# Two experts' 64-row down-products, each in one half of the array, instead of two products padded with zero rows

## The chip, the cores and the metric

The kernel runs on one core of a Trainium2 chip. The metric is the time of one execution in device microseconds (us). The five engines that the profile shows are TensorE (PE, with its weight loads as PEld), VectorE (DVE), ScalarE (ACT), GpSimd (POOL) and SyncE (SP); each runs its own instruction stream, and the streams meet at semaphores.

## What is computed

Two layers follow each other on an activation of 4 x 256 tokens with 256 features. The change touches only the second layer's mixture of experts: 64 experts, 6 of them for each of the 1024 tokens, at most 192 tokens for one expert, and 176 inner features in each expert.

```
x = x + s * g                               # layer 0: linear attention times a gated FFN
xn = layernorm(x)
s = attention_1(xn)
# the mixture of experts, E = 64, D = 256, F = 176, C = 192 slots for each expert
buf[e, pos] = xn[token]                     # the tokens that chose expert e, in order
g = einsum('ecd,efd->ecf', buf, w_gate)
u = einsum('ecd,efd->ecf', buf, w_up)
eo = einsum('ecf,edf->ecd', silu(g) * u, w_down)     # the down-projection
y[token] += eo[e, pos] * weight
out = x + s * silu(y + shared_expert(xn))
```

## The kernel before

After layer 0 and the attention of layer 1, the tokens' rows are scattered by expert into a DRAM tensor (`slots`). Then the expert loop runs: 32 pairs of experts, 8 turns of 4 pairs (`turns`, line 344; the last turn is written out, since it writes to another region). Each engine has its own copy of the loop (`body`), and every step stands in an if/else on the expert's size (`by_size`, line 374): an expert with more than 128 tokens has a *rest* of up to 64 slots, computed as well, and others haven't. The sizes are read from memory into a register on each engine (`full_of`, line 365).

For a pair, TensorE does the following in this order.

- Gate and up products of the first expert, then of the second (line 952): three column blocks of 112, 128 and 112 weight columns, each over two blocks of input features. A float32 product shows in the trace as two MATMUL records, each with its own weight load; below such a record is called a pass.
- The transposes of the next pair's slots (line 864).
- The down-projection (lines 962 to 974). The 176 inner features are cut into `FA` = 112 and `FC` = 64. For the first expert and then for the second, and in each for its 128 main slots and then for its rest: a product over 112 rows (`ha`, line 970; here called *a*) and a product over 128 rows (`hc`, line 971; here called *c*) that accumulates into the same output.

Both experts' 64-row weights lie above each other in one 128-row tile (`rdc`): the first expert's in partitions 0 to 63, the second's in 64 to 127. Product *c* of one expert uses all 128 rows: `hc` of that expert holds its activations in its own half and zeros in the other (written once before the loop, lines 1331 and 1332), so the other expert's weights are multiplied by zero. In a pair without rests the passes are a0 a0 c0 c0 a1 a1 c1 c1, with the number of the expert.

Around it: ScalarE takes the gates through silu (line 721), VectorE multiplies by the up products into `hc` (line 1345) and `ha` (line 1348) and raises `s_he`, for which the down-projection of that expert waits. Before the pair's first down product TensorE also waits for `s_ya`, which ScalarE raises when it has weighed the previous pair's outputs. When an expert's down-projection is done, `s_de` rises: ScalarE weighs the output out of PSUM (line 732), GpSimd scatters it to DRAM by an indirect DMA (line 569), and once both experts are done SyncE loads the weights of the pair four further on into the same buffers.

After the loop, the parts of all tokens are loaded back (line 485) and summed on TensorE (lines 984 and 988) and VectorE; those of the last two pairs come from a region of their own (`late`).

Of the kernel before, what the change touches and what calls it, by code (L numbers as in the profile page):

```python
# [17 lines left out]
P = 128  # L18
# [9 lines left out]
B, S, D = 4, 256, 256  # L28
# [31 lines left out]
FA = 112  # L60
FC = F - FA
# [27 lines left out]
def program(nc, x_d, wqkv_d, wout_d, lut_d, guidx_d, didx_d, wq_d, wk_d, wv_d, wo_d,  # L89
            gate_d, wgu_d, wda_d, wdc_d, shg_d, shu_d, shd_d, out_d, stage=2):  # L90
    ctx = ExitStack()
    with ctx:
# [3 lines left out]
        def sem(name):  # L96
            return ctx.enter_context(nc.semaphore(name))

        ps = ctx.enter_context(nc.psum_tensor("ps", [P, 8, 512], F32))
# [38 lines left out]
        hc = H[:, 4096:4096 + 768].rearrange("p (b e n) -> p b e n", b=2, e=2)  # L138
# [21 lines left out]
        ha = L[:, 0:768].rearrange("p (b e n) -> p b e n", b=2, e=2)  # L160
# [4 lines left out]
        rda = [ring[:, u, 1408:1920].rearrange("p (e d) -> p e d", e=2) for u in range(UNROLL)]  # L165
        rdc = [ring[:, u, 1920:2176] for u in range(UNROLL)]
# [112 lines left out]
        s_ue = sem("s_ue")  # L279
        s_se = sem("s_se")  # L280
        s_he = sem("s_he")
        s_de = sem("s_de")
        s_ya = sem("s_ya")
        s_add = [[sem(f"s_add{b}{e}") for e in range(2)] for b in range(UNROLL)]
        s_more = [[sem(f"s_more{b}{e}") for e in range(2)] for b in range(UNROLL)]
# [86 lines left out]
        def by_size(eng, full, step):  # L372

            with eng.If(full):
                step(P, REST)
            with eng.Else():
                step(P, 0)
# [12 lines left out]
        def _(sp):  # L390
# [77 lines left out]
            def body(q, turn, last):  # L468
                for u in range(UNROLL):
                    if not last:  # L470

                        sp.wait_ge(s_te, 2 * q + (2 * u + 2))
                        sp.wait_ge(s_meta, 2 * q + (2 * u + 2))
                        load_slots(q + (u + UNROLL), u, full_of(sp, q + (u + UNROLL)))
                        sp.wait_ge(s_de, 2 * q + (2 * u + 2))
                        load_weights(q + (u + UNROLL), u)

            turns(sp, body)
# [127 lines left out]
        def _(act):  # L606
# [24 lines left out]
            for j, (f, hf) in enumerate(GU):  # L631
                m = fsize(f)
# [43 lines left out]
            for j, (kind, n) in enumerate(JOBS):  # L676
# [12 lines left out]
                elif kind == "score":  # L689
# [5 lines left out]
                    if n == B - 1:  # L695
                        for i, (f, hf) in enumerate(GU1):
                            m = fssize(f)
# [4 lines left out]
                elif kind in ("mixed", "shared"):  # L702
                    out = mixed if kind == "mixed" else shared
# [5 lines left out]
            def body(q, turn, last):  # L709
                full = full_of(act, q)  # L710
                for u in range(UNROLL):
                    b = u % 2
                    if u < UNROLL - 1 or not last:
                        next_full = full_of(act, q + (u + 1))
                    for e in range(2):
                        def silus(first, rest):
                            n = first + rest
                            act.wait_ge(s_gue, 2 * q + (2 * u + e + 1))

                            gates = ps[0:FA, 2 + 2 * e, 0:2 * CAP].rearrange("p (j n) -> p j n", j=2)  # L720
                            act.activation(sg[0:FA, b, e, :, 0:n], gates[:, :, 0:n], ACT.Silu).then_inc(s_se, 1)  # L721

                        by_size(act, full[e], silus)
                    if u < UNROLL - 1 or not last:
                        take_slots(1 - b, 2 * q + (2 * u + 3), next_full[0])
                    for e in range(2):
                        def weigh(first, rest):
                            act.wait_ge(s_de, 2 * q + (2 * u + e + 1))
                            act.wait_ge(s_added, q + (u + 1))
                            for j, m in ((0, first), (1, rest)):  # L730
                                if m:
                                    ins = act.activation(ye[0:m, u, e, j], ps[0:m, 6 + e, j * D:(j + 1) * D], ACT.Copy,  # L732
                                                         scale=weight[0:m, u, e, j:j + 1])
                            ins.then_inc(s_ya, 1)

                        by_size(act, full[e], weigh)
                    full = next_full
# [9 lines left out]
        def _(pe):  # L747
# [12 lines left out]
            for i in range(3 * DC * NH):  # L760
                m, hf = QKV_ORDER[i // NH], i % NH
# [4 lines left out]
                for c in range(DC):  # L766
                    mm = pe.matmul(ps[:, 4 + i % 4], wqkv[:, c, m * P:(m + 1) * P], xT[:, c, half[hf]],  # L767
                                   start=c == 0, stop=c == DC - 1)
                mm.then_inc(s_qkv, 1)

            for k in range(LUT):
# [5 lines left out]
                for i in range(PIECES):  # L777
                    for n in range(WD_BANKS):
                        mm = pe.matmul(ps[:, n], diag[:, k, i], dmask[:, k % DMASKS, n * 512:(n + 1) * 512],  # L779
                                       start=k == 0 and i == 0, stop=k == LUT - 1 and i == PIECES - 1)  # L780
# [158 lines left out]
            def body(q, turn, last):  # L939
                full = full_of(pe, q)  # L940
                for u in range(UNROLL):
                    b = u % 2
                    pe.wait_ge(s_we[u], 48 * turn + 48)
                    for e in range(2):
                        def gate_up(first, rest):
                            n = first + rest
                            pe.wait_ge((s_te0, s_te1)[e], q + (u + 1))
                            for out, lo, m, s in ((ps[0:FA, 2 + 2 * e, 0:n], 0, FA, None),
                                                  (ps[:, 2 + 2 * e, CAP:CAP + n], 2 * FA, 2 * FC, s_gue),
                                                  (ps[0:FA, 3 + 2 * e, 0:n], FA, FA, s_ue)):  # L950
                                for c in range(DC):
                                    mm = pe.matmul(out, rgu[u][:, e, c, lo:lo + m], xeT[:, b, e, c, 0:n],  # L952
                                                   start=c == 0, stop=c == DC - 1)
                                if s is not None:
                                    mm.then_inc(s, 1)

                        by_size(pe, full[e], gate_up)
                    if u < UNROLL - 1 or not last:
                        next_full = full_of(pe, q + (u + 1))
                        for e in range(2):  # L960
                            transpose_slots((u + 1) % UNROLL, e, turn + ((u + 1) // UNROLL + 1), next_full[e])
                    for e in range(2):
                        def down(first, rest):
                            if e == 0:
                                pe.wait_ge(s_ya, 2 * q + (2 * u + 2))
                            pe.wait_ge(s_he, 2 * q + (2 * u + e + 1))
                            for j, m in ((0, first), (1, rest)):
                                if m:
                                    out, slot = ps[0:m, 6 + e, j * D:(j + 1) * D], slice(j * P, j * P + m)
                                    pe.matmul(out, ha[0:FA, b, e, slot], rda[u][0:FA, e], start=True, stop=False)  # L970
                                    mm = pe.matmul(out, hc[:, b, e, slot], rdc[u], start=False, stop=True)  # L971
                            mm.then_inc(s_de, 1)

                        by_size(pe, full[e], down)
                    full = next_full

            turns(pe, body)
# [440 lines left out]
```

## Time and profile before

| | us |
|---|---|
| median of 3 runs | 455.77 (454.79 to 457.74) |
| the profiled execution | 453.99 |
| its span, first to last instruction | 452.3 |
| expert loop on TensorE, in the profile | 231.79 to 418.12 |

All stretches below are in us from the start of the span of that profiled execution. In a timeline, a row shows the start, the time until the end of the last of the merged instructions, the engine, the line, the operation with rows*columns of the weights and the moving operand, and how many were merged. The ends of matmuls are modelled, so that neighbouring rows overlap; the starts are what is compared.

### The profile page before, as it was taken

The numbers are of one execution on the slowest core, as the hardware profiler recorded it, in microseconds if no ns is written. First come the engines' busy times: TensorE is split into PE (matmuls) and PEld (weight loads), VectorE is DVE, ScalarE is ACT, GpSimd is POOL, SyncE is SP. The second block draws the span as 40 slices with busy tenths as digits, with TensorE's granted clock in tenths as the row PEclk, the third lists the DMA queues.
The fourth block names the chain that finished last, engine by engine and source line by source line (L and its number), as shares of the span: only waits on it lengthen the run. The fifth ranks groups of instructions, "written<-read, shape, count | busy, mean of one in ns | idle before, by whom it ended". The sixth has DMA issues, their size and how long they took to land.

```text
span 452.3 us, 9001 instructions
## 1 busy us (share of the span) xinstructions
PE 409.9 (91%) x2014; PEld 300.1 (66%) x2015; DVE 253.5 (56%) x675; ACT 153.3 (34%) x321; POOL 175.7 (39%) x184
## 2 busy tenths in 40 slices
PE   0999998968979897999989999999999999999684
PEld 0544443326856545448868998899889888897463
DVE  4999999999885968512122332434233313343356
ACT  1794021120234660511223343443344333443001
POOL 8980000048112067777604334253534343535100
PEclk9999999998999889899999999999999999999999
DMA  7999999963020012222246987899789957943993
GB/s 257 335 320 271 319 372 410 331 216 110 1 64 1 1 52 102 105 97 86 72 119 220 290 281 215 293 325 292 236 246 316 313 158 262 284 133 113 416 409 141
DMA packets 49662, 97.05 MB, mean 215 GB/s; under 512 B 6765, under 2 KB 24933, under 8 KB 49633
## 3 DMA queue, kind: packets, MB, share of 16 engines
q1 hardware_dynamic: 43632, 85.17, 58.7%
q0 software_dynamic: 5856, 11.54, 7.4%
q8 instruction: 12, 0.20, 0.2%
q14 instruction: 18, 0.14, 0.1%
q10 hardware_dynamic: 144, 0.01, 0.0%
HBM read 60.95 MB, written 39.93 MB: 223 GB/s over the span
## 4 chain that ended last, share of the span: by engine, by line
PE 54%; DVE 20%; POOL 10%; issue 7%; DMA 6%; ACT 1%; ACTq 1%; POOLq 1%; SPq 0%; DVEq 0%
PE ps L952 20%; POOL slots L554 9%; PE ps L970 8%; PE ps L971 7%; PE ps L767 5%; PE ps L812 4%; PE ps L864 4%; PE ps L779 3%; DMA ring<-late 3%; DVE ring L1076 2%; PE ps L822 2%; DVE ring L1071 2%; DVE H L1030 1%; DMA late<-H,target 1%; DVE stats L1000 1%
## 5 line engine op out<-in xcount | busy, mean ns | idle before, releaser
L569 POOL DMA_INDIRECT parts<-H,target x73 | 70.2, 962 | 117.1 <-ACT H L732 72.6
L952 PE MATMUL ps<-A,ring 128*112 128x128 f32 (+3 forms) x768 | 100.5, 287 | 1.6 <-issue 1.3
L952 PEld LDWEIGHTS ps<-A,ring 128*112 128x112 f32 (+1 forms) x768 | 95.7, 182 | 8.6 <-issue 7.5
L1345 DVE TENSOR_TENSOR H<-ps,L 64x128 f32<-64x128 f32 (+1 forms) x64 | 19.8, 309 | 113.9 <-ACT L L721 111.2
L554 POOL DMA_INDIRECT slots<-R,addr_u x48 | 48.7, 1014 | 34.2 <-issue 34.2
L732 ACT ACTIVATE H<-ps,weight 128x256 f32<-128x256 f32 (+1 forms) x79 | 35.6, 470 | 55.1 <-PE ps L971 53.5
L970 PE MATMUL ps<-ring,L 112*128 112x256 f32 (+1 forms) x158 | 48.5, 388 | 0.6 <-DVE L L1348 0.4
L971 PE MATMUL ps<-ring,H 128*128 128x256 f32 (+1 forms) x158 | 47.1, 379 | 0.0
L791 PE MATMUL ps<-xT,W 128*128 128x512 f32 (+1 forms) x88 | 39.2, 598 | 4.8 <-DVE H L1030 3.6
L721 ACT ACTIVATE L<-ps 112x256 f32<-112x256 f32 (+1 forms) x64 | 26.0, 408 | 50.0 <-PE ps L952 48.8
L791 PEld LDWEIGHTS ps<-xT,W 128*128 128x128 f32 (+1 forms) x88 | 15.9, 187 | 27.7 <-issue 26.1
L538 POOL TENSOR_TENSOR A<-A 128x512 f32<-128x512 f32 x4 | 8.1, 2034 | 66.5 <-DVE A L1120 66.5
L971 PEld LDWEIGHTS ps<-ring,H 128*128 128x128 f32 (+1 forms) x158 | 28.4, 180 | 5.9
L970 PEld LDWEIGHTS ps<-ring,L 112*128 112x128 f32 (+1 forms) x158 | 24.2, 179 | 9.2 <-issue 6.5
L812 PE MATMUL ps<-W,H 128*128 128x256 f32 (+1 forms) x96 | 22.5, 397 | 4.2 <-DVE H L1030 4.2
L904 PE MATMUL ps<-xT,W 128*128 128x512 f32 (+1 forms) x48 | 22.5, 630 | 3.9 <-ACT L L692 3.9
L812 PEld LDWEIGHTS ps<-W,H 128*128 128x128 f32 (+1 forms) x96 | 19.1, 201 | 7.8 <-issue 5.0
L532 POOL TENSOR_SCALAR R<-ident_b,lut_p 128x128 bf16<-128x128 bf16 x18 | 23.9, 1343 | 0.2 <-POOL lut_p L525 0.2
L864 PE MATMUL ps<-ident,A 128*128 128x128 f32 x158 | 22.6, 273 | 1.0 <-DMA A<-slots 1.0
L1307 DVE COPY A<-ps 128x256 f32<-128x256 f32 (+1 forms) x32 | 14.9, 466 | 12.6 <-PE ps L864 11.9
L767 PE MATMUL ps<-xT,H 128*128 128x512 f32 x48 | 21.1, 598 | 0.0
L779 PE MATMUL ps<-R 128*128 128x512 bf16 x96 | 20.9, 379 | 0.0
(168 smaller groups left out, 583.7 us busy)
## 6 DMA issues: line engine op xcount, KB each, us to landing
ring<-in_wgu SPq DMA_DIRECT2D x32, 704.0 KB, 4.6
slots<-zeros SPq DMA_DIRECT2D x1, 12384.0 KB, 52.4
A<-slots SPq DMA_DIRECT2D x64, 129.0 KB, 3.3
ring<-in_wda SPq DMA_DIRECT2D x32, 224.0 KB, 4.9
parts<-zeros SPq DMA_DIRECT2D x1, 6144.0 KB, 66.2
R<-parts SPq DMA_DIRECT2D x8, 768.0 KB, 11.9
late<-zeros SPq DMA_DIRECT2D x1, 4096.0 KB, 38.3
ring<-in_wdc SPq DMA_DIRECT2D x32, 128.0 KB, 5.4
```

Source lines behind the costliest of these rows:

```text
L554: pool.indirect_dma_start(out=slots, out_offset=bass.IndirectOffsetOnAxis(ap=addr_u[:, n:n + 1], axis=0), in_=rows[:, t, k], in_offset=Non ...
L569: pool.indirect_dma_start(out=out, in_=ye[0:m, u, e, j], out_offset=bass.IndirectOffsetOnAxis(ap=target[0:m, u, e, j:j + 1], axis=0), in_o ...
L721: act.activation(sg[0:FA, b, e, :, 0:n], gates[:, :, 0:n], ACT.Silu).then_inc(s_se, 1)
L732: ins = act.activation(ye[0:m, u, e, j], ps[0:m, 6 + e, j * D:(j + 1) * D], ACT.Copy, scale=weight[0:m, u, e, j:j + 1])
L767: mm = pe.matmul(ps[:, 4 + i % 4], wqkv[:, c, m * P:(m + 1) * P], xT[:, c, half[hf]], start=c == 0, stop=c == DC - 1)
L779: mm = pe.matmul(ps[:, n], diag[:, k, i], dmask[:, k % DMASKS, n * 512:(n + 1) * 512], start=k == 0 and i == 0, stop=k == LUT - 1 and i == ...
L791: mm = pe.matmul(ps[0:last - first, 2 * (j % 2) + bank], wgu0[:, c, lo + first:lo + last], xT[:, c, half[hf]], start=c == 0, stop=c == DC - 1)
L812: mm = pe.matmul(ps[:, 4 + t // 2, t % 2 * D:(t % 2 + 1) * D], h0[0:m, f, t * P:(t + 1) * P], wd0[0:m, f], start=f == 0, stop=f == FT - 1)
L864: mm = pe.transpose(ps[:, e, lo:lo + P], xe[:, u, e, j, c * P:(c + 1) * P], ident[:])
L952: mm = pe.matmul(out, rgu[u][:, e, c, lo:lo + m], xeT[:, b, e, c, 0:n], start=c == 0, stop=c == DC - 1)
L970: pe.matmul(out, ha[0:FA, b, e, slot], rda[u][0:FA, e], start=True, stop=False)
L971: mm = pe.matmul(out, hc[:, b, e, slot], rdc[u], start=False, stop=True)
```

## The change

The semaphore `s_de` becomes two, `s_de0` and `s_de1`, one for each expert. On TensorE the down-projection of a pair is written out for the four combinations of sizes. In each, the main products *a* of both experts come first; then the products *c* of both, each over only its own 64 rows of `hc` and `rdc` (partitions 0 to 63 or 64 to 127); then the rests, which keep their form (*a* over 112 rows, *c* over 128 rows with zeros). The zeros are still written, since the rests need them.

```
-                    for e in range(2):
-                        def down(first, rest):
-                            if e == 0:
-                                pe.wait_ge(s_ya, 2 * q + (2 * u + 2))
-                            pe.wait_ge(s_he, 2 * q + (2 * u + e + 1))
-                            for j, m in ((0, first), (1, rest)):
-                                if m:
-                                    out, slot = ps[0:m, 6 + e, j * D:(j + 1) * D], slice(j * P, j * P + m)
-                                    pe.matmul(out, ha[0:FA, b, e, slot], rda[u][0:FA, e], start=True, stop=False)
-                                    mm = pe.matmul(out, hc[:, b, e, slot], rdc[u], start=False, stop=True)
-                            mm.then_inc(s_de, 1)
-
-                        by_size(pe, full[e], down)
+                    pe.wait_ge(s_ya, 2 * q + (2 * u + 2))
+                    pe.wait_ge(s_he, 2 * q + (2 * u + 1))
+
+                    def downs_of(*sizes_of):
+
+                        def out(e, j):
+                            m = sizes_of[e][j]
+                            return ps[0:m, 6 + e, j * D:(j + 1) * D], slice(j * P, j * P + m)
+
+                        more = [e for e in range(2) if sizes_of[e][1]]
+                        for e in range(2):
+                            if e == 1:
+                                pe.wait_ge(s_he, 2 * q + (2 * u + 2))
+                            to, slot = out(e, 0)
+                            pe.matmul(to, ha[0:FA, b, e, slot], rda[u][0:FA, e], start=True, stop=False)
+                        for e in range(2):
+                            to, slot = out(e, 0)
+                            own = slice(e * FC, (e + 1) * FC)
+                            mm = pe.matmul(to, hc[own, b, e, slot], rdc[u][own], start=False, stop=True)
+                            if e not in more:
+                                mm.then_inc((s_de0, s_de1)[e], 1)
+                        for e in more:
+                            to, slot = out(e, 1)
+                            pe.matmul(to, ha[0:FA, b, e, slot], rda[u][0:FA, e], start=True, stop=False)
+                            pe.matmul(to, hc[:, b, e, slot], rdc[u], start=False,
+                                      stop=True).then_inc((s_de0, s_de1)[e], 1)
+
+                    by_size(pe, full[0], lambda *m: by_size(pe, full[1], lambda *n: downs_of(m, n)))
```

On ScalarE the weighing of expert e waits for its own semaphore, and SyncE waits for both before it loads the next weights:

```
-                            act.wait_ge(s_de, 2 * q + (2 * u + e + 1))
+                            act.wait_ge((s_de0, s_de1)[e], q + (u + 1))
...
-                        sp.wait_ge(s_de, 2 * q + (2 * u + 2))
+                        sp.wait_ge(s_de0, q + (u + 1))
+                        sp.wait_ge(s_de1, q + (u + 1))
```

How the order of TensorE's instructions changes is seen at two places. The first is the start of the down-projection in the first pair of a turn. Before, one branch (on the first expert's size) comes ahead of the waits for `s_ya` and `s_he`, and what follows it is the code of the first expert with a rest, up to the jump to its end. In the rows `ring` and `L` are the operands of *a*, `ring` and `H` those of *c*; 128x256 is a main product, 64x256 a rest.

```order
L374 COMPARE_AND_BRANCH
L965 ISA
L966 REGISTER_ALU [waits s_ya]
L970 MATMUL ps<-ring,L 128x256 [waits s_he]
L971 MATMUL ps<-ring,H 128x256
L970 MATMUL ps<-ring,L 64x256
L971 MATMUL ps<-ring,H 64x256
L374 UNCONDITIONAL_BRANCH
```

At the same place of the changed kernel, in the case that both experts have rests:

```order
L964 ISA
L965 REGISTER_ALU [waits s_ya]
L375 COMPARE_AND_BRANCH [waits s_he]
L375 COMPARE_AND_BRANCH
L978 MATMUL ps<-ring,L 128x256
L978 MATMUL ps<-ring,L 128x256 [waits s_he]
L982 MATMUL ps<-ring,H 128x256 x2
L987 MATMUL ps<-ring,L 64x256
L988 MATMUL ps<-ring,H 64x256
L987 MATMUL ps<-ring,L 64x256
L988 MATMUL ps<-ring,H 64x256
```

The first expert's wait for `s_he` now stands on a branch, with a second branch behind it and only then the first product; the second expert's wait stands right behind the first product *a* instead of behind *a* and *c*; and the rests come last.

The second place is the end of the same down-projection where no expert has a rest, with the branch of the next pair behind it. Before, it is the second expert's code alone, since the first's stands further up:

```order
L966 ISA
L970 MATMUL ps<-ring,L 128x256 [waits s_he]
L971 MATMUL ps<-ring,H 128x256
L376 UNCONDITIONAL_BRANCH
L374 COMPARE_AND_BRANCH [waits s_we1]
L947 REGISTER_ALU
```

Now the case without rests holds both experts:

```order
L978 MATMUL ps<-ring,L 128x256
L978 MATMUL ps<-ring,L 128x256 [waits s_he]
L982 MATMUL ps<-ring,H 128x256 x2
L377 UNCONDITIONAL_BRANCH
L375 COMPARE_AND_BRANCH [waits s_we1]
L949 REGISTER_ALU
```

Both experts' *a* stand together, and both *c* stand last, right ahead of the next pair's gate products.

## Rows read from the trace of the kernel before

**Rows 1.** The page: busy time of the engines, share of the span, instructions
```profile
PE 409.9 (91%) x2014; PEld 300.1 (66%) x2015; DVE 253.5 (56%) x675; ACT 153.3 (34%) x321; POOL 175.7 (39%) x184
```
**Rows 2.** Window of the expert loop: length, busy PE, PEld, DVE, ACT, POOL, PEclk, DMA
```profile
231.79:418.12 186.33, 185.44 (x1237) 163.88 (x1238) 64.81 (x317) 72.92 (x173) 73.99 (x77) 1.00 0.79 245
```
**Rows 3.** Instructions by line and form, TensorE: passes of the down-projection
```profile
L970 PE MATMUL ps<-ring,L 112*128 112x256 f32 x128 | 38.9, 384 | 0.6 <-DVE L L1348 0.4
L971 PE MATMUL ps<-ring,H 128*128 128x256 f32 x128 | 38.1, 378 | 0.0
...
L970 PE MATMUL ps<-ring,L 112*64 112x256 f32 x30 | 9.7, 405 | 0.0
```
**Rows 4.** Timeline of TensorE: end of a pair with one rest, pair without
```profile
329.24 0.59 PE L971 MATMUL ps<-ring,H 128*128 128x256 f32 x2
329.76 0.65 PE L970 MATMUL ps<-ring,L 112*64 112x256 f32 x2
330.24 0.60 PE L971 MATMUL ps<-ring,H 128*64 128x256 f32 x2
330.77 2.89 PE L952 MATMUL ps<-A,ring 128*112 128x128 f32 x24
333.50 0.60 PE L864 MATMUL ps<-ident,A 128*128 128x128 f32 x4
...
335.24 0.59 PE L971 MATMUL ps<-ring,H 128*128 128x256 f32 x2
335.67 2.80 PE L952 MATMUL ps<-A,ring 128*112 128x128 f32 x24
338.31 0.60 PE L864 MATMUL ps<-ident,A 128*128 128x128 f32 x4
```
**Rows 5.** Timeline of TensorE's weight loads: the first load of a rest
```profile
323.12 0.19 PEld L970 LDWEIGHTS ps<-ring,L 112*64 112x64 f32 x2 [0.33 <-issue]
```
**Rows 6.** Timeline of TensorE where the first down product waits for VectorE
```profile
284.05 0.70 PE L970 MATMUL ps<-ring,L 112*128 112x256 f32 x2 [0.42 <-DVE L L1348]
284.58 0.60 PE L971 MATMUL ps<-ring,H 128*128 128x256 f32 x2
```
**Rows 7.** Timelines of VectorE: line 1348 in four pairs, both experts in one
```profile
283.70 0.29 DVE L1348 TENSOR_TENSOR L<-ps,L 112x128 f32<-112x128 f32 x1
...
292.58 0.29 DVE L1348 TENSOR_TENSOR L<-ps,L 112x128 f32<-112x128 f32 x1
...
293.82 0.29 DVE L1348 TENSOR_TENSOR L<-ps,L 112x128 f32<-112x128 f32 x1
...
303.17 0.29 DVE L1348 TENSOR_TENSOR L<-ps,L 112x128 f32<-112x128 f32 x1
...
409.55 0.36 DVE L1348 TENSOR_TENSOR L<-ps,L 112x192 f32<-112x192 f32 x1
```
**Rows 8.** Timelines of TensorE: first down product of three of these pairs
```profile
293.77 0.60 PE L970 MATMUL ps<-ring,L 112*128 112x256 f32 x2
...
303.75 0.60 PE L970 MATMUL ps<-ring,L 112*128 112x256 f32 x2
...
409.54 0.60 PE L970 MATMUL ps<-ring,L 112*128 112x256 f32 x2
```
**Rows 9.** Line 374 on TensorE's sequencer: ns min/median/max, first and last start
```profile
L374 PEldq COMPARE_BRANCH  x237: 65/202/426, 229.3 to 415.9; - x119
```
**Rows 10.** Waits of weight loads, 240 to 410: us in total, times, longest
```profile
PEld ps L970 <- DVE L L1348: 1.0, 2, 0.7
```
**Rows 11.** Timelines of TensorE, ScalarE and GpSimd near the end of the loop
```profile
413.58 2.89 PE L952 MATMUL ps<-A,ring 128*112 128x128 f32 x24
...
411.62 0.83 ACT L732 ACTIVATE H<-ps,weight 128x256 f32<-128x256 f32 x2 [1.72 <-PE ps L971]
...
413.31 0.97 POOL L569 DMA_INDIRECT late<-H,target  x1 [1.72 <-ACT H L732]
```
**Rows 12.** The chain that ended last, from 395 on: start, us, what
```profile
420.06 6.24 DMA late<-H,target
```

More of the change, by code:

```diff
@@ L281, in program @@
         s_he = sem("s_he")
-        s_de = sem("s_de")
+        s_de0 = sem("s_de0")
+        s_de1 = sem("s_de1")
         s_ya = sem("s_ya")
```

## The prediction, made before the changed kernel ran

> **What bounds the kernel now.** I read the page first, then windows, then the timeline of the loop. The page has TensorE busy for 91% of the span and no other engine above 66% [rows 1]. The change lies inside the expert loop, so the loop's own window counts: of its 186.33 us TensorE is busy for 185.44, at a granted clock of 1.00 (the 2.4 GHz level), while VectorE, ScalarE and GpSimd stand at 65 to 74 us and the DMA engines at 0.79 [rows 2]. Here time is won or lost on TensorE almost one for one, if nobody else becomes late.
>
> The down-projection has 128 passes of product a and 128 of product c for main slots: 32 pairs x 2 experts x 2 passes [rows 3]. Their listed mean (378 to 384 ns) is not their price, since they overlap. The price is the distance of starts: two passes of c begin at 335.24 and what follows at 335.67 [rows 4], 0.43 us for two, 0.215 each. Rests add 30 passes of a with 64 weight columns [rows 3], so 15 experts have one. The loop's timeline shows how they fall: 19 pairs without rests, 9 where only the second expert has one, 2 where only the first has, 2 with both.
>
> **What is removed.** No pass goes. Each c keeps 128 weight columns, two passes and 256 moving columns; it only uses 64 rows. A gain can come only from two passes running at once in the two halves. The order of issue decides how many: c0 c0 c1 c1. The second pass of c0 needs the half that its first pass is using, and both passes of c1 stand behind it. If passes start in the order in which they stand, only the second c0 and the first c1 can share time: one pass of 0.215 us in each pair, 6.9 us over 32 pairs. The bounds are none (0) and both (0.43 us a pair, 13.8 us). No row shows two passes at once, so this is the largest unknown. I take one pass, as it is what the order itself allows.
>
> The Trainium skill, "TensorE: Matmul & The Clock Gate", section Part 3 (its mechanism and its span model), says that matmuls start in program order, that a weight load can be pulled ahead where row groups differ, and that packed products take little more than one. Its order rule gives the one pass that I take; its span model for two packed products would give both passes, which is my second rival.
>
> **What is added: the array's shape changes twice in each pair.** Rests show what another shape costs. Their 64 weight columns follow a c with 128: starts at 329.24, 329.76, 330.24, 330.77 [rows 4]. The distance is 0.52 where the shape changes, against 0.43: 0.09 us. Then the two passes of a take 0.48, 0.05 more. On the way back the distance is 0.53 (0.09 to 0.10 more), and the following gate products need 2.73 us (330.77 to 333.50) against 2.64 in the next pair (335.67 to 338.31) [rows 4]: another 0.09. The weight loads show why: the load of the new shape starts only at 323.12, after 0.33 us in which its unit was idle for no wait that the profile names [rows 5]. So I read: 0.09 until the array is free, plus the first weight load uncovered. Uncovered, a load of 128 columns costs 0.10: after a wait the two passes of a take 0.53 (284.05 to 284.58) instead of 0.43 [rows 6].
>
> The Trainium skill, "TensorEngine Tiling (Array Packing)", section Tiling Modes (key properties), says that changing the tiling mode, not just the tile, drains the engine. The trace agrees for columns (the 0.09 us above); no row shows it for row halves.
>
> I take the same for the 64-row shape: 0.19 to enter (0.09 + 0.10), 0.18 to leave towards gates, 0.14 to leave towards a rest. The bounds are nothing (two halves with all columns may count as the same shape) and twice the 0.09 (0.18 us a pair more, 5.8 us). Then, per pair, with 0.215 gained:
> - no rest (19): 0.37 - 0.215 = +0.155, together +2.9 us
> - rest of the second only (9): before 0.32, after 0.19 + 0.14 + 0.18 = 0.51; -0.025 each, -0.2
> - rest of the first only (2): before 0.14 + 0.19 = 0.33, after 0.51; -0.035 each, -0.1
> - both (2): before 0.65, after 0.51, as both rests now share one change; -0.355 each, -0.7
>
> The sum on the array is +1.9 us. With shape changes for nothing it would be -7.5 us (32 x 0.215 and 0.33 in each pair with both).
>
> **The second expert's wait moves up.** Its a used to follow 0.87 us after the first a; now it follows after 0.435. VectorE's product for it ends at 294.11 (293.82 + 0.29) in a pair whose first a starts at 293.77 [rows 7, 8]. A signal takes 0.06 (283.99 to 284.05) [rows 6, 7], the uncovered load 0.10: start at 294.27 instead of 294.205, 0.065 late. In the pair at 409.54 the same sum gives 410.07 instead of 409.975, 0.10 late. Twelve pairs are like the former, six like the latter (those with four transposes); the others have 0.2 us to spare. 12 x 0.065 + 6 x 0.10 = 1.4 us, between 0 and twice that.
>
> **A wait now stands ahead of two branches.** Before, TensorE branched first and then waited for the first expert's s_he; now the wait stands on the first branch. A branch takes 202 ns of the sequencer [rows 9] and some 0.07 to the next instruction, so two take 0.54 us after the signal. Queued behind it is the whole down-projection. In most pairs the signal comes early and hides that: 292.87 for a first product at 293.77, 0.90 us [rows 7, 8]. At the start of turns it is late: two pairs wait for it already [rows 10], and there I count 0.55 each. At the starts of other turns little is spare, as 303.46 to 303.75 [rows 7, 8]; I count 0.25 for two of them. Together 1.6 us; 0 if the sequencer hides it, 3 if more turns are hit.
>
> **The end.** The first expert's signal now rises after both c. In pairs without rests ScalarE starts 0.6 us later on it, which its idle time hides. The last pair but one has both rests: its first expert was weighed at 411.62, 1.96 us before the next pair's gates at 413.58, and GpSimd began its row of scatters at 413.31 [rows 11]. With rests last, that start moves some 1.2 us towards the pair's end (two passes of a and two of c, 0.87, stay behind its signal instead of twice that and two borders), of which the shorter pair returns 0.35. The chain to the end runs through these scatters and the landing of the last one, 6.24 us beside other transfers [rows 12], which may take up part of it; I take 0.5, between 0 and 0.9.
>
> **Sum.** 1.9 + 1.4 + 1.6 + 0.5 = +5.4 us on the profiled execution's 453.99 us (span 452.3 and 1.7 around it), 459.4. That execution is 1.8 us below the median of 455.77, so the median should become 461.2 us. 1% is 4.6 us, about what a measurement of this kernel can tell from no change.
>
> **Rivals.**
> 1. *The halves don't overlap at all*, as with float32 passes that take the whole array each. Then 6.9 us of gain are missing: +12.3, 468.1 us. For it: no row shows two passes at once. Against it: the halves write different PSUM banks and read different partitions.
> 2. *Both passes overlap.* If each half has a queue of its own, c1 starts beside the first c0: another 6.9 us, -1.5, 454.3 us. For it: operands are independent. Against it: in the timeline every pass starts in order.
> 3. *The row halves need no change of shape.* All 128 columns stay, and the shape change that the trace shows is one of columns alone. Place: the two borders of each c block; price: -9.4 us against my sum, so -4.0, 451.8 us. It ends faster than before as soon as borders cost less than four tenths of what I take (9.4 - 5.4 = 4.0 us left). Against it: the mechanism in the rows (a load that can't run ahead into an array in use) would fit rows as well.
> 4. *The change doesn't do what it says*: a half product runs as a full one with idle rows. No border, no overlap; only the two pairs with both rests gain 0.7: +2.8, 458.6 us.
>
> **How the numbers follow.** Chances: forecast 0.47, rivals 0.18, 0.10, 0.13 and 0.07, others 0.05. The forecast's own range is 457 to 464; two thirds of it lie over 1% above 455.77 (0.32). With rival 1 (0.18) and 0.03 of the others: slower 0.53. Within 1%: the rest of the forecast (0.15), most of rival 2 (0.08), rival 4 (0.07), half of rival 3 (0.07): 0.37. Faster: the other half of rival 3 and what is left, 0.10. The range 452.5 to 468.5 reaches from the upper part of rival 3 to rival 1.
>
> **What would show it.** Right: in the loop of the changed kernel the second pass of c0 and the first of c1 start within a few hundredths of a us; the block of four passes takes 0.215 us less than 0.87 plus borders; the first load at each border has idle time before it, as at 323.12; a pair without rests that follows another grows by 0.16 to 0.25 us. Wrong: four passes at four distances of 0.215 (rival 1), starts of c0 and c1 side by side (rival 2), weight loads that run ahead across the border (rival 3), no s_he wait ahead of the second a, or a loop whose pairs don't grow where the signal is late.

## The result, and the profile after

The changed kernel takes 453.65 us (median of 20 runs, 452.13 to 455.84), the kernel before 455.35 us in the same job (20 runs, 453.54 to 457.74). The ratio is 0.9964, 95% interval [0.995, 0.9977]: 0.36% or 1.6 us less, a small gain inside the 1% band, where 461.2 us and most likely a loss had been forecast. The profiled execution took 452.42 us (span 450.7), 1.57 us less than that of before (453.99, span 452.3).

The page shows TensorE's own busy time shorter by 2.0 us [rows 1], its weight loads by 16.3, and nobody else far from where they were:

```profile
PE 407.9 (91%) x2012; PEld 283.8 (63%) x2015; DVE 254.0 (56%) x675; ACT 151.5 (34%) x321; POOL 176.3 (39%) x184
```

The passes by line and form answer to [rows 3]. Passes of *c* now have 64 rows; their mean alone (428 against 378 ns) would say that they became slower, while the group's busy time fell from 38.1 to 22.5 us. That group counts a moment once however many passes fill it, so passes lie on top of each other:

```profile
L978 PE MATMUL ps<-ring,L 112*128 112x256 f32 x128 | 34.9, 394 | 0.8 <-issue 0.4
...
L982 PE MATMUL ps<-ring,H 64*128 64x256 f32 x128 | 22.5, 428 | 0.0
```

How many, one pair without rests shows. First its timeline on TensorE:

```profile
293.36 1.10 PE L978 MATMUL ps<-ring,L 112*128 112x256 f32 x4
294.39 0.70 PE L982 MATMUL ps<-ring,H 64*128 64x256 f32 x4
295.02 0.36 PE L954 MATMUL ps<-A,ring 128*112 128x128 f32 x1
```

From the first pass of *c* to the next gate product is 0.63 us for four passes. Before, two passes of one *c* alone took 0.43 [rows 4]. The same timeline, cut to the stretch 294.38 to 294.60, shows how many passes begin at once:

```profile
294.08 0.38 PE L978 MATMUL ps<-ring,L 112*128 112x256 f32 x1
294.39 0.49 PE L982 MATMUL ps<-ring,H 64*128 64x256 f32 x2
```

Two passes of line 982 start within this window, and both are over 0.49 us after the first start. In the trace's records they start at 294.388 and 294.395, and the other two passes follow at 294.708 and 294.715; of these the former raises the first expert's signal and the latter the second's, so each two hold one pass of either expert. The first pass of the second expert starts ahead of the second pass of the first, behind which it stands in the program. Both passes of a pair are shared, not one.

The weight loads of the same stretch:

```profile
293.25 0.30 PEld L978 LDWEIGHTS ps<-ring,L 112*128 112x128 f32 x2
293.76 0.30 PEld L978 LDWEIGHTS ps<-ring,L 112*128 112x128 f32 x2 [0.20 <-DVE L L1365]
294.39 0.30 PEld L982 LDWEIGHTS ps<-ring,H 64*128 64x128 f32 x4 [0.33 <-issue]
295.02 0.17 PEld L954 LDWEIGHTS ps<-A,ring 128*112 128x112 f32 x1 [0.33 <-issue]
```

At both borders of the half products the first load has 0.33 us of idle time ahead of it that no wait explains, the same figure as at a rest before [rows 5]: going over to row halves costs what a change of shape cost there. The second line shows the second expert's wait for VectorE. Of the 0.20 us that the load is late, 0.067 reach the passes: the two passes of the second expert's *a* lie 0.282 apart in the records, and 0.215 in the pairs in which its signal is in time.

The loop, from the first gate product of the first pair to that of the last one (the window starts at 231.79 and ends at 413.58 before [rows 2, 11]), shrinks from 181.79 us to:

```profile
232.33:411.65 179.32, 177.55 (x1204) 143.67 (x1204) 64.04 (x313) 69.03 (x168) 70.36 (x73) 1.00 0.81 248
```

That is -2.47. The loop starts 0.54 later, although nothing ahead of it was changed, and what follows it is 0.33 longer (450.7 - 411.65 = 39.05 against 452.3 - 413.58 = 38.72): -2.47 + 0.54 + 0.33 = -1.60, the difference of the spans.

### The profile page after: what moved, and what is told of

It is laid out like the page before. It is cut to its first block, busy times and chain, and to the rows that moved or that the text cites. A ratio compares the mean times of both kernels' runs of the same rounds, so it can differ in the third digit from the quotient of the medians.

```text
span 450.7 us, 9018 instructions
## 1 busy us (share of the span) xinstructions
PE 407.9 (91%) x2012; PEld 283.8 (63%) x2015; DVE 254.0 (56%) x675; ACT 151.5 (34%) x321; POOL 176.3 (39%) x184
## 4 chain that ended last, share of the span: by engine, by line
PE 55%; DVE 20%; POOL 9%; issue 7%; DMA 6%; POOLq 1%; ACT 1%; SPq 0%; DVEq 0%; ACTq 0%
PE ps L954 22%; POOL slots L556 9%; PE ps L978 6%; PE ps L769 5%; PE ps L982 4%; PE ps L814 4%; PE ps L866 4%; PE ps L781 3%; DVE ring L1093 2%; DMA ring<-late 2%; PE ps L824 2%; PE ps L987 2%; DMA late<-H,target 2%; DVE ring L1088 2%; DVE H L1047 1%
## 5 line engine op out<-in xcount | busy, mean ns | idle before, releaser
L954 PE MATMUL ps<-A,ring 128*112 128x128 f32 (+3 forms) x768 | 102.0, 289 | 2.3 <-issue 2.2
L954 PEld LDWEIGHTS ps<-A,ring 128*112 128x112 f32 (+1 forms) x768 | 94.4, 182 | 13.8 <-issue 13.8
L734 ACT ACTIVATE H<-ps,weight 128x256 f32<-128x256 f32 (+1 forms) x79 | 33.4, 469 | 57.5 <-PE ps L982 40.8
L978 PE MATMUL ps<-ring,L 112*128 112x256 f32 x128 | 34.9, 394 | 0.8 <-issue 0.4
L978 PEld LDWEIGHTS ps<-ring,L 112*128 112x128 f32 x128 | 20.4, 189 | 6.4 <-DVE L L1365 3.4
L982 PE MATMUL ps<-ring,H 64*128 64x256 f32 x128 | 22.5, 428 | 0.0
L1365 DVE TENSOR_TENSOR L<-ps,L 112x128 f32<-112x128 f32 (+1 forms) x64 | 19.7, 307 | 0.9
```

What stands on the lines that cost most here:

```text
L978: pe.matmul(to, ha[0:FA, b, e, slot], rda[u][0:FA, e], start=True, stop=False)
L982: mm = pe.matmul(to, hc[own, b, e, slot], rdc[u][own], start=False, stop=True)
```

## The experiments

**Does the second half product cost anything?** The changed kernel without it:

```
-                            pe.matmul(to, ha[...], rda[u][0:FA, e], start=True, stop=False)
-                        for e in range(2):
+                            mm = pe.matmul(to, ha[...], rda[u][0:FA, e], start=True, stop=e == 1)
+                            if e == 1 and e not in more:
+                                mm.then_inc(s_de1, 1)
+                        for e in range(1):
```

> The changed kernel without the second expert's 64-row product for the main slots (its part of the down-projection is left out, its signal rises with its product a). Theory, both passes of the two halves run at once: the product was free, so the time stays that of the changed kernel, 453.7 us, within 0.7. First rival, only one pass in each pair is shared: 32 x 0.215 us less, about 446.8. Second rival, nothing is shared and the gain came from elsewhere: 32 x 0.43 less, about 439.9.

It took 453.62 us (10 runs; ratio to before 0.9968 [0.9947, 0.9989]), the changed kernel's own time within the intervals. In the profiles the loop from its second pair's first gate product to the last pair's takes 172.80 us against 172.71. Its block of two passes is as long as the block of four, 0.63 us:

```profile
294.63 0.70 PE L984 MATMUL ps<-ring,H 64*128 64x256 f32 x2
295.26 2.01 PE L954 MATMUL ps<-A,ring 128*112 128x128 f32 x16
```

So the second product was free. The Trainium skill, "TensorE: Matmul & The Clock Gate", Part 3 (the span model), puts the span of packed products at that of one and some 4 ns for each further one; in the changed kernel the second starts 7 ns after the first, which is near that.

**Is it order or a queue of its own?** The first expert's half product is issued twice, ahead of the second's:

```
-                        for e in range(2):
+                        for e in (0, 0, 1):
...
```

> The changed kernel with the first expert's 64-row product issued twice ahead of the second expert's (its part is added twice). Theory, each half takes its passes from a queue of its own: the second expert's first pass starts within 0.02 us of the very first pass although four passes stand ahead of it, the block lasts four passes instead of two, and the time is 32 x 0.43 = 13.8 us longer, about 467.5. Rival, passes start in the order of the program and the profile's pairs are laid out by the compiler within neighbouring products: the second expert's first pass starts 0.43 us or more after the first, the block lasts five or six passes, and the time is 20.6 to 27.5 us longer, 474 to 481.

A single run took 467.25 us, the number of queues of their own. Some 1.6 us of it belong to the loop's first pair, which ran in part at a lower clock (last section); the loop from the second pair to the last, without that, takes 185.40 us against 172.71, which is 0.42 for each of its 30 pairs. The timeline of one pair, first its whole block, then cut to 300.10 to 300.13 and to 300.42 to 300.45:

```profile
300.11 1.13 PE L983 MATMUL ps<-ring,H 64*128 64x256 f32 x6
301.17 0.69 PE L954 MATMUL ps<-A,ring 128*112 128x128 f32 x4
...
300.11 0.49 PE L983 MATMUL ps<-ring,H 64*128 64x256 f32 x2
...
300.11 0.71 PE L983 MATMUL ps<-ring,H 64*128 64x256 f32 x4
```

Two passes begin at once, two more 0.32 us later, and only then the last two of the first expert. In the records the second expert's first pass starts at 300.123, 13 ns after the first expert's first and ahead of three more passes of that expert that stand before it in the program. Six passes take 1.06 us (300.11 to 301.17): the 0.63 of one shared product and 0.43 for another alone. The Trainium skill's sentence in Part 3 of that page, that products start and end in program order, does not hold across the two halves here.

**What is the halving worth without the new order?** The changed kernel with *c* over all 128 rows again:

```
-                            own = slice(e * FC, (e + 1) * FC)
-                            mm = pe.matmul(to, hc[own, b, e, slot], rdc[u][own], start=False, stop=True)
+                            mm = pe.matmul(to, hc[:, b, e, slot], rdc[u], start=False, stop=True)
```

> The changed kernel's order, signals and branches, with both products c over 128 rows with zero rows as before: only the halving is undone. Theory, the halving gains 0.43 us a pair and pays 0.37 (no rest) or 0.19 (rests) for its change of shape: 19 x 0.06 + 13 x 0.24 = 4.2 us slower than the changed kernel, about 457.9, that is 2.5 us slower than before. Rival, the gain of the change comes from the order, the merged rests and the signals: this kernel is as fast as the changed one, 453.7.

It took 456.00 us (12 runs; 1.0031 [1.0012, 1.005]), 1.4 us more than before. A pair without rests on TensorE:

```profile
295.29 1.09 PE L978 MATMUL ps<-ring,L 112*128 112x256 f32 x4
296.23 1.03 PE L981 MATMUL ps<-ring,H 128*128 128x256 f32 x4
297.09 2.80 PE L954 MATMUL ps<-A,ring 128*112 128x128 f32 x24
```

Four passes of *c* take 0.86 us without borders (296.23 to 297.09), against 0.63 with halves; the entry costs another 0.09 (*a* to *c* 1.03 us against 0.94), so the down part is 0.14 shorter, and the following gate products give 0.09 of it back. The order and its signals cost 1.4 us, the halving returns 3.05 (1.0031 - 0.9964 = 0.0067 of 455 us), less than expected. The four pairs without rests that end a turn of the loop are 0.09 to 0.17 us longer in the changed kernel than here, as TensorE idles longer there, behind the last product, until the loop's branch and the next turn's first instructions are done; that part of the gain is lost.

**Is the wait ahead of the branches to blame?** The first expert's wait moves back behind both branches:

```
-                    pe.wait_ge(s_he, 2 * q + (2 * u + 1))
...
-                            if e == 1:
-                                pe.wait_ge(s_he, 2 * q + (2 * u + 2))
+                            pe.wait_ge(s_he, 2 * q + (2 * u + e + 1))
```

> The changed kernel with the wait for the first expert's s_he moved from ahead of the two branches to the first product behind them. Theory, the two branches stand bare behind the late signal at the starts of turns (0.5 us in two pairs, 0.25 to 0.3 in two, less in others): 1.6 us less than the changed kernel, about 452.0, and the first product follows the signal by 0.06 us in those pairs. Rival, those pairs are late for another reason (ScalarE's own start of a turn): no change, 453.7.

453.00 us (12 runs; 0.9944 [0.9924, 0.9963]), 0.9 less than the changed kernel by the ratios, whose intervals overlap. The trace shows the delay directly. Changed kernel, VectorE's product for the first expert and TensorE behind it, at the start of a turn:

```profile
302.84 0.29 DVE L1365 TENSOR_TENSOR L<-ps,L 112x128 f32<-112x128 f32 x1
...
303.69 1.13 PE L978 MATMUL ps<-ring,L 112*128 112x256 f32 x4
```

and the same pair with the wait behind the branches:

```profile
304.44 0.29 DVE L1363 TENSOR_TENSOR L<-ps,L 112x128 f32<-112x128 f32 x1
...
304.79 1.33 PE L976 MATMUL ps<-ring,L 112*128 112x256 f32 x4
```

From the end of the product to the first pass: 303.69 - 303.13 = 0.56 us, then 304.79 - 304.73 = 0.06. This very pair still took 5.24 us instead of 5.13, since VectorE's product itself came later behind the pair's first gate product; three other pairs at starts of turns became 0.31 to 0.32 shorter.

**And the second expert's wait?** In pairs without rests its *a* goes last, behind both halves (order a0, c0, c1, a1, where c1 starts its sum):

```
-                        for e in range(2):
-                            if e == 1:
-                                pe.wait_ge(s_he, 2 * q + (2 * u + 2))
-                            pe.matmul(... a of e ..., start=True, stop=False)
-                        for e in range(2):
-                            mm = pe.matmul(... c of e ..., start=False, stop=True)
+                        product(0, 0, ha, slice(0, FA), True, False)
+                        for e in range(2):
+                            if e == 1 and late:
+                                pe.wait_ge(s_he, 2 * q + (2 * u + 2))
+                            mm = product(e, 0, hc, slice(e * FC, (e + 1) * FC), e == 1 and late, e == 0 or not late)
+                        if late:
+                            mm = product(1, 0, ha, slice(0, FA), False, True)
```

> The changed kernel; in pairs without rests the second expert's product a comes behind both halves, so its s_he wait has the change of shape to hide in. Theory, the wait right behind the first a makes the second start 0.07 to 0.1 us late in some 12 of these pairs: about 1.0 us less than the changed kernel, 452.6, and no gap ahead of the halves. Rival, the shape's border needs the same wait anyway or the border from the halves to a costs more than that to the gates: no change, 453.7, or slower.

452.53 us (6 runs; 0.995 [0.9931, 0.997]). By medians that is too near the changed kernel to count, so the loop is compared: its second pair's first gate product to the last pair's, since the first pair differs by another cause (last section). Windows of the changed kernel, of the wait behind the branches and of *a* last:

```profile
238.94:411.65 172.71, 170.94 (x1163) 138.34 (x1162) 61.79 (x302) 67.31 (x164) 70.36 (x73) 1.00 0.82 253
```

```profile
240.54:411.90 171.36, 170.67 (x1164) 137.91 (x1163) 61.68 (x302) 67.19 (x164) 70.21 (x73) 1.00 0.83 254
```

```profile
240.06:412.05 171.99, 171.10 (x1164) 138.76 (x1163) 61.99 (x302) 69.15 (x164) 70.23 (x73) 1.00 0.82 253
```

The first mend is worth 1.35 us there, of which 0.93 fall to the starts of turns and 0.42 to their ends; the second is worth 0.72. Each is the difference of two single executions.

**Both mends together.** The two edits above in one kernel.

> The second product a last (pairs without rests) and the first wait behind the branches, together. Theory, both costs add up: 1.0 and 0.9 us less than the changed kernel, about 451.8, ratio to before 0.992. Rival, one hides the other (a late signal is paid once, at either place): 452.7.

451.26 us (6 runs; 0.9925 [0.99, 0.9951]); the same stretch of the loop takes 170.99 us (239.62 to 410.61), 1.72 less than the changed kernel, where the two alone returned 1.35 and 0.72. So one does not hide the other, though they don't add up in full.

**If changes of shape cost so much, what do the rests' own cost?** The kernel before, without halves, but with rests over 128 weight columns: the stationary slice is moved so that the 64 wanted rows come last, and ScalarE reads them there.

```
-  ps[0:m, 6 + e, j * D:(j + 1) * D]
+  ps[j * (P - m):j * (P - m) + m, 6 + e, j * D:(j + 1) * D]
...
-  out, slot = ps[0:m, 6 + e, j * D:(j + 1) * D], slice(j * P, j * P + m)
+  out, slot = ps[:, 6 + e, j * D:(j + 1) * D], slice(j * m, j * m + P)
```

> The kernel before, with the rests' products over 128 weight columns (64 slots of the main part are computed again and not read), so that the array never changes shape in the loop. Theory, the shape's borders cost what the rows show: 9 x 0.32 + 2 x 0.33 + 2 x 0.65 = 4.8 us less than before, about 450.5, ratio 0.989, and no idle weight loads at the rests. Rival, the gaps at the rests come from the branch or the signals there: no change, 455.4.

451.22 us (6 runs; 0.9922 [0.9904, 0.994]), 3.6 us less than before with no product saved. A pair's end with a rest on TensorE:

```profile
271.53 0.59 PE L971 MATMUL ps<-ring,H 128*128 128x256 f32 x2
271.97 0.59 PE L970 MATMUL ps<-ring,L 112*128 112x256 f32 x2
272.40 0.60 PE L971 MATMUL ps<-ring,H 128*128 128x256 f32 x2
272.83 3.43 PE L952 MATMUL ps<-A,ring 128*112 128x128 f32 x24
```

All distances are 0.43 to 0.44, where a rest of 64 columns had 0.52, 0.48 and 0.53 [rows 4]. In the loop, from the second pair's first gate product to the last pair's, it returned 4.33 us (170.61 against 174.94), near the 4.8 expected, although one pair at a turn's start was 0.76 us longer. There VectorE had waited for GpSimd's `s_added` and so came to the pair late; this kernel's line stands first, that of before second, and the pairs start at 299.07 and 300.59:

```profile
299.79 0.15 DVE L1316 TENSOR_SCALAR target<-A 128x1 uint32<-128x1 f32 x1 [2.06 <-POOLq L590]
```

```profile
300.10 0.15 DVE L1316 TENSOR_SCALAR target<-A 128x1 uint32<-128x1 f32 x1 [0.84 <-POOLq L590]
```

Behind the loop its profile is 0.97 longer than before (39.69 against 38.72), so that less of the gain reaches the end.

**All three together**: both mends, the second *a* last in every pair, and rests of 128 columns, which ScalarE reads as in the run before. Against the kernel with both mends:

```
-                            return ps[0:m, 6 + e, j * D:(j + 1) * D], slice(j * P, j * P + m)
+                            return ps[:, 6 + e, j * D:(j + 1) * D], slice(j * m, j * m + P)
...
-                        late = not more
+                        late = True
```

> The kernel of both mends, with the second product a behind the halves in every pair and the rests over 128 weight columns: one change of shape in and one out in every pair. Theory, 13 pairs save the border between halves and rests (0.14 us) and six their late start (0.09): 2.3 us less than with both mends, about 449.5, ratio 0.987, and only about 1 us faster than the kernel before with full rests, as the halves gain 0.43 a pair and pay 0.38. Rival, halves in every pair are worth 0.2 us a pair even beside full rests: 444.

451.29 us (6 runs; 0.9914 [0.9896, 0.9932]). The last three are not told apart by their intervals. All lie below both kernels, but the halves add little to full-width rests: a pair of the same kind takes 4.77 against 4.81 us, or 6.49 against 6.53, 0.04 less. That is near what 0.43 gained less 0.19 and 0.18 of borders leaves, 0.06. The loop from the second pair to the last is the shortest of all:

```profile
240.44:410.16 169.72, 168.55 (x1163) 143.26 (x1162) 62.05 (x302) 70.61 (x164) 70.23 (x73) 1.00 0.82 257
```

That is 0.89 us less than with full rests alone (about 1 was expected) and 1.27 less than with both mends (2.3 was expected). The expected 449.5 was not reached. The starts of turns alone lost 0.50 against both mends: two pairs took 5.69 and 5.21 us there instead of 4.86 and 4.79, where VectorE had again waited for `s_added`, and another became 0.47 shorter.

## Why the prediction was wrong, and where it held

**The step that failed** is "I take one pass, as it is what the order itself allows". The order of the program does not bind passes in different halves: both passes of *c* are shared in each pair (294.388 and 294.395, and the kernel without the second product takes the same time). That is the prediction's second rival, at a chance of 0.10. Its sum was -1.5 us against the measured -1.6, so the sign of the answer hung on this one step: 6.9 us, 32 passes of 0.215. That rival's sum comes so near is in part luck, as the last paragraphs of this section show. The argument against that rival, that every pass of the timeline starts in order, came from a trace in which every pass used all halves and could not have shown anything else.

**The borders** held. Taken were 0.19 in and 0.18 out; the trace has 0.309 from the last pass of *a* to the first of *c* (0.215 + 0.09), the two passes 0.32 apart (0.10 more), 0.306 from the last pass of *c* to the gate product, and 0.09 in the following gate products. The Trainium skill's "TensorEngine Tiling (Array Packing)", Tiling Modes, says that a change of mode drains the array; for row halves the trace now agrees: the first pass behind the change starts 0.09 us later than one of the same shape. Rival 3 falls with it, and rivals 1 and 4 with the shared passes.

**Pair by pair**, with 0.215 more shared, the step on the array gives -0.06 for a pair without rests, -0.24 with a rest of the second only, -0.25 of the first only, -0.57 with both. Measured from first gate product to first gate product: -0.05 (or +0.01 where the second expert's signal is late), -0.23 (or -0.14), -0.21 and -0.25, -0.39. The last holds 0.095 for a late second signal and 0.09 in gate products behind the halves of the pair ahead; without these it is -0.57 too.

**The second expert's wait** was there. The waits of weight loads, 240 to 410, list it 15 times against 2 [rows 10]:

```profile
PEld ps L954 <- issue: 11.5, 29, 0.7
PEld ps L982 <- issue: 10.0, 30, 0.3
PEld ps L987 <- issue: 4.0, 12, 0.3
PEld ps L978 <- DVE L L1365: 3.1, 15, 0.2
```

In nine of these pairs the second pass of that *a* is 0.067 late, in six, all with a rest of the second or of both, 0.095: 1.2 us, near the 1.4 taken. The order that avoids it in pairs without rests, eight of the fifteen, returned 0.72 with what it changed elsewhere. The other lines are the borders: 30 entries into the halves, 12 ways on to rests, and 29 returns to gate products, with 0.33 us and more ahead of the load.

**The wait ahead of two branches**: 0.55 in two pairs and 0.25 in two others, 1.6 us together, had been taken. The signal-to-pass time rose from 0.06 to 0.56 in two pairs and from 0.30 to 0.56 in two others, which grew by 0.23 and 0.25, and moving the wait gave 1.35 us of the loop back (0.9 by the ratios). In the two pairs of 0.56 the signal itself came 0.55 and 0.53 us earlier behind the pair's first gate product, so they still came out 0.19 and 0.16 shorter than before. ScalarE had started these turns earlier: in the profile of before, one of its register loads (line 365) took 0.75 and 0.71 us there, in that of the changed kernel 0.29. With loads of 0.29 the kernel before with full rests took 5.22 and 5.21 us for these pairs, against 5.59 and 5.53 before. So part of the 2.47 that the loop gained, by an estimate from the signals about 1 us, belongs to two slow loads in one execution and not to the change. The longer idle time at the ends of turns (0.13 to 0.15 us more than before in three pairs) was in no step; what it hangs on was not tried.

**The end**: the first late scatter was to start some 1.2 us nearer to the pair's end. Its row on GpSimd answers to [rows 11]:

```profile
412.58 0.97 POOL L571 DMA_INDIRECT late<-H,target  x1 [2.25 <-ACT H L734]
```

It starts 0.93 us behind the last pair's first gate product (411.65), where it was 0.27 ahead of it: 1.20. The chain that ended last shows what became of it, first in the changed kernel, then before [rows 12]:

```profile
419.25 6.96 DMA late<-H,target
427.64 9.99 DMA ring<-late
```

```profile
427.72 11.47 DMA ring<-late
```

Counted from that gate product, the last scatter landed 1.84 us later (14.56 against 12.72), but the load behind it took 1.48 less. The net is the 0.33 of the result, for 0.5 taken; the scatters and their landing cost more than the prediction allowed (0 to 0.9), and the shorter load was in no step. In the other profiles this load took 9.75 to 12.79, and no run shows on what that hangs.

**The sum.** With both passes shared the prediction's terms give -2.0 us in the loop (-5.0 on the array, +1.4, +1.6) and +0.5 behind it. The profiles have -2.47 and +0.33, and 0.54 ahead of the loop for which the change gives no reason. The steps on the array are met pair by pair; that the total is met to 0.1 us is luck.

## What to carry to other kernels

Products in different row halves of TensorE ran side by side here even out of the program's order, so packing two half-height products saved a whole product; but each change of the array's shape cost some 0.09 us and one uncovered load, 0.37 us for entry and exit, and that ate nearly all of the 0.43 saved. Count changes of shape before counting rows: padding the 64-column products to the full 128 was worth 3.6 us here (4.3 in the loop), the halving 3.05 (3.2 in the loop). A wait belongs behind the branches, next to the instruction that needs it, and where a trace can't show two things at once for lack of any chance to, its order is no evidence that they can't. As TensorE became faster, the starts of turns, where VectorE waits for GpSimd, took back part of the gain.

## What the runs showed of the hardware that was not expected

Each half kept an order of its own: the first pass of one half started 13 ns after the first of four passes of the other half that all precede it in the program, and weight loads of both halves ran side by side.

The clock at the loop's entry differs between executions. Just ahead of the loop in the changed kernel and in the one with the wait behind the branches, 225 to 235 (length, busy PE, and so on; the granted clock is the third column from the end):

```profile
225.00:230.00 5.00, 4.72 (x22) 3.79 (x20) 0.00 (x0) 0.98 (x3) 0.00 (x0) 1.00 0.32 87
230.00:235.00 5.00, 3.59 (x26) 3.30 (x27) 1.50 (x9) 1.10 (x3) 0.00 (x0) 1.00 0.48 124
```

```profile
225.00:230.00 5.00, 2.51 (x12) 1.87 (x10) 0.00 (x0) 1.12 (x2) 0.00 (x0) 1.00 0.31 87
230.00:235.00 5.00, 3.60 (x18) 3.25 (x19) 1.04 (x8) 0.76 (x2) 0.00 (x0) 0.72 0.52 125
```

Where TensorE had been busy for 2.51 of the 5 us, the clock of the next stretch was 0.72, so part of it ran at the lower level, 1.2 GHz; where it had been busy for 4.72, it stayed at 1.00. The first pair then took 8.17 us (232.37 to 240.54) instead of 6.61 (232.33 to 238.94). Five of the ten profiles show this, the others do not, among the latter those of before and after, so the comparison of these two is free of it. Single executions of one kernel differ by more (452.13 to 455.84 us for the changed one).
